# Attention output divided by a shuffle, weight shift in the first group, and two queues for the first loads

## The chip, the cores and the metric

One core of a Trainium2 chip runs the whole program in one launch. The metric is the device time of one execution in microseconds (us). The kernel before was run three times: 1817.16 us in the median, from 1812.55 to 1822.8. Profiles are of one execution each.

## The reference

64 images of 3x224x224 are cut into 14x14 patches of 16x16 (196 tokens an image, 768 numbers each). All is float32.

```
h = patches(x) @ W.T + b                      # 64 x 196 x 192
a = layernorm(h)
q, k, v = a@wq.T+bq, a@wk.T+bk, a@wv.T+bv     # 12 heads of 16; q, k rotated on half the angles
h = h + (softmax(q k^T / 4) v) @ wo.T + bo
g = layernorm(h);  e = argmax(g @ Wg + bg)    # one of 4 experts per token
h = h + gelu(g @ W1[e] + b1[e]) @ W2[e] + b2[e]
```

## The kernel before

The program has two phases. Phase 1 does everything up to the choice of the expert, phase 2 the experts, in 101 tiles of 128 tokens gathered by expert. The change is in phase 1.

Phase 1 works in 16 groups of four images (7 tiles of 112 tokens). Its bodies are a prologue (patches, q, k and v of group 0), "first" (group 0), 14 times "mid", "last" (group 15) and "tail". A body has four steps, one per image, and a step has twelve slots, one per head. Each engine runs through the same list of jobs in the same order; the lists are written out by hand as tables of (job, slot), lines 83 to 92. In each slot TensorE makes the scores of a head five slots ahead (L697, for the row maximum), the transposed scores of this head (L715, for the exponential), the jobs of the slot, and in slots 1, 5 and 9 the product of four heads' probabilities with v (L727) into o_bank. VectorE takes the row maximum (L1049), ScalarE the exponential (L905).

There are two score banks, so TensorE's scores of a head wait for the row maximum of two heads before (`max_made`). The transposed scores of slot n wait for the exponential of slot n-2 (`exp_made`). Three banks "work" go round among all other TensorE jobs, so each such job waits until the one three before it was read.

The output of attention: ScalarE copies o_bank to oT in slots 7, 11 and 2 of the next step (`read_o`, L813). oT is [128, 3, 196]: head 4q+j lies on partitions 32j to 32j+16, of which number 16 is the sum of the exponentials (v has a column of ones). In the next step TensorE turns oT, slots 3 and 4 (`trO`, L648), VectorE divides from the work bank, slots 3 and 6 (`divide`, L952 and L953), TensorE turns the result back in slot 8 (`trN`, L657), ScalarE copies it to onT (L813), and in slot 10 TensorE multiplies by wo (`wo_product`, L666), two matmuls of 96 or 97 rows a tile. VectorE adds it to h in slot 11 (L963). `negmax` (L1056 to L1059) puts the row maxima of the next image into bf16 pieces, TensorE turns them (`trM`, slot 9). For the next group, `make` jobs run patches (L587, L593), norm (L946), the turn trH (L608), the product qk (L618), POOL's rotation (L1263 to L1270) and the turn trQ (L629).

SP issues the loads: x tiles (L443), and `stack` (L495, L500), which stores the pieces of q and k to DRAM and loads them back as qst and kst, six loads each. In the body "first" it also loads W1 (`prepare_phase2`, L466 to L472). `shift_w1` (L803) and `add_shift` (L1193, L1194) subtract a mean from W1 in the slots 2 and 4 of the last group. Routing jobs (`hot`, `seen`, `route`, `place`) run in slots 10 and 11 of step 1 and 1 and 2 of step 2.

Of the kernel before, what the change touches and what calls it, by code (L numbers as in the profile page):

```python
# [141 lines left out]
def body_jobs(kind):  # L142
# [19 lines left out]
ADJUST_SLOTS = (2, 4)  # L162
WORK_JOBS = ("adjust", "patchA", "trH", "qk", "trQ", "V", "trO", "trN", "wo", "trM", "route")
# [98 lines left out]
def build(nc, xT, wtok, wqk, wv, wo, w1, b1, w2, btok, bqk, bv, bo, wg, bg, b2, rope_cos, rope_sin,  # L262
# [6 lines left out]
    with ExitStack() as whole:  # L269
# [27 lines left out]
        w1_loaded = sem("w1_loaded")  # L297
# [17 lines left out]
        with ExitStack() as ctx:  # L315
# [7 lines left out]
            wo_sb = s1("wo_sb", [KC + 1, 2, E])  # L323
# [34 lines left out]
            rden = s1("rden", [QC, 2, NH])  # L358
            on = s1("on", [QC, 2, E])
            onT = s1("onT", [KC + 1, 2, GT])  # L360
# [53 lines left out]
            rden_made = sem("rden_made")  # L414
# [17 lines left out]

            block = ctx.enter_context(nc.Block(no_gpsimd_drain=True))

            @block.sync
            def _(sp):
# [8 lines left out]
                for t in range(2):  # L445
# [3 lines left out]
                consts = [(ident, ident_in), (onT[0:KC, :, 0:2 * E], wqk), (onT[KC:KC + 1, 1, 0:2 * E], bqk),  # L449
                          (cos_in, rope_cos.rearrange("p t a d -> p (t a d)")),  # L450
                          (sin_in, rope_sin.rearrange("p t a d -> p (t a d)")), (wv_sb[0:KC], wv), (wv_sb[KC:KC + 1, 1, :], bv),
                          (wo_sb[0:KC], wo), (wo_sb[KC:KC + 1, 1, :], bo), (wg_sb, wg), (bg_sb, bg),
# [10 lines left out]
                def prepare_phase2(e):  # L463

                    low, high = w1[:, :, 0, :], w1[:, :, 1, :]
                    sp.dma_start(w1a_sb[0:KC, e, :], low[:, e, :]).then_inc(w1_loaded, 16)  # L466
                    sp.dma_start(w1a_sb[KC:128, e, :], high[0:128 - KC, e, :]).then_inc(w1_loaded, 16)
                    for f in range(2):
                        sp.dma_start(w1b_sb[64 * f:64 * f + 64, e, :],
                                     high[128 - KC:KC, e, f * HID // 2:(f + 1) * HID // 2]).then_inc(w1_loaded, 16)  # L470
                    row = (b1[0], low[0], low[64], high[128 - KC])[e]
                    sp.dma_start(shift_rows[NE * e:NE * e + NE], row).then_inc(w1_loaded, 16)  # L472
# [11 lines left out]
                def stack(group, f):  # L484
# [13 lines left out]
                    for n in range(NSPLIT):  # L498
                        for dst, q, which in ((qst, 0, Q_PARTS[n]), (kst, 1, K_PARTS[n])):
                            sp.dma_start(dst[n:SK:NSPLIT, f, :, :].rearrange("d h t -> d (h t)"),  # L500
                                         parts_d[f][which, q].rearrange("(d h) x -> d (h x)", d=HD)
                                         ).then_inc(stacked[f], 16)
# [68 lines left out]
            def _(pe):  # L571
# [72 lines left out]
                def trO(bd, i, c, image):  # L644
                    bank, written = begin(bd, i, "trO", c)
                    pe.wait_ge(o_read, (image + 1) * 3)
                    for q in range(3):
                        mm = pe.transpose(bank[0:QC, q * 128:(q + 1) * 128], oT[:, q, c * QC:(c + 1) * QC],  # L648
                                          ident[:, :])
                    mm.then_inc(written, 1)  # L650

                def trN(bd, i, image):
                    bank, written = begin(bd, i, "trN", 0)
                    wait_read(bd, i, "trO", 1)
                    for c in range(2):
                        for k in range(2):
                            mm = pe.transpose(bank[0:KC, c * TOK + k * QC:c * TOK + (k + 1) * QC],  # L657
                                              on[:, k, c * KC:(c + 1) * KC], ident[0:QC, 0:QC])
                    mm.then_inc(written, 1)

                def wo_product(bd, i, tiles, image):
                    bank, written = begin(bd, i, "wo", tiles)
                    wait_read(bd, i, "trN", 0)
                    for n, t in enumerate(tiles):
                        for c in range(2):
# [66 lines left out]
                def do_jobs(bd, i, slot, image):  # L732
                    for job, arg in bd.jobs(i, slot):
# [12 lines left out]
                        elif job == "trO":  # L746
                            trO(bd, i, arg, image - 1)
                        elif job == "trN":
                            trN(bd, i, image - 1)
# [9 lines left out]
                def run(bd):  # L759
                    groups_at[0] = bd.g  # L760
                    if bd.kind == "prologue":
                        for n in range(ROUNDS):
                            do_jobs(bd, 0, n, 0)
                            if n == FIRST_SCORES:
                                pe.wait_ge(consts_set, 2)
                                pe.wait_ge(pool_set, 5)
# [28 lines left out]
                def shift_w1(bd, i, n):  # L795
# [3 lines left out]
                    if n == 0:  # L799
                        pe.wait_ge(w1_loaded, 16 * 5 * NE)  # L800
# [10 lines left out]
            def _(act):  # L811
# [3 lines left out]
                def do_jobs(bd, i, slot, image):  # L815
                    for job, arg in bd.jobs(i, slot):
# [6 lines left out]
                        if job not in ("trH", "qk", "trQ", "V", "trN", "trM"):  # L823
# [27 lines left out]
                        elif job == "trN":  # L851
                            a = ((i - 1) % GI) * TOK
                            copy(onT[0:KC, :, a:a + TOK],
                                 bank[0:KC, 0:2 * TOK].rearrange("p (c t) -> p c t", c=2)).then_inc(read, 1)
# [15 lines left out]
                def read_o(image, q, before=None):  # L870
                    act.wait_ge(pv_written, image * NH + 4 * q + 4)
                    if before is not None:

                        b, n = before
                        act.wait_ge(work_written[b], n + 1)
                    copy(oT[:, q, :], o_bank[:, 0:TOK]).then_inc(o_read, 1)

                def run(bd):
                    if bd.kind == "prologue":
                        for n in range(ROUNDS):  # L880
                            do_jobs(bd, 0, n, 0)
                        do_jobs(bd, 1, 1, -1)
                        return
# [6 lines left out]
                    for i in range(GI):  # L890
                        image = bd.g * GI + i
                        start_up = bd.kind == "first" and i == 0
                        for slot in range(NH):
                            if slot == 2 and not start_up:
                                read_o(image - 1, 2)
                            if slot == 7:
                                read_o(image, 0, None if start_up else bd.bank(i, "trO", 1))
# [11 lines left out]

                all_bodies(act, run)  # L910

            @block.vector
            def _(dve):
# [35 lines left out]
                def divide(bd, i, c, image):  # L949
                    bank, read, n = reader(bd, i, "trO", c)  # L950
                    view = bank[0:QC, 0:3 * 128].rearrange("p (h d) -> p h d", d=32)
                    chain(dve.reciprocal(rden[:, c, :], view[:, :, HD]), rden_made, 2 * image + c + 1)  # L952
                    dve.tensor_tensor(on[:, c, :].rearrange("p (h d) -> p h d", d=HD), view[:, :, 0:HD],  # L953
                                      rden[:, c, :].unsqueeze(2).to_broadcast([QC, NH, HD]),
                                      ALU.mult).then_inc(read, 1)
# [118 lines left out]
                def do_jobs(bd, i, slot, image, late=None):  # L1074

                    for job, arg in bd.jobs(i, slot):
# [14 lines left out]
                        elif job == "divide":  # L1091
# [585 lines left out]
```

## Time and profile before

| | |
|---|---|
| median of three runs | 1817.16 us |
| profiled execution | 1813.55 us |
| its span | 1811.7 us |
| TensorE (PE) busy | 1673.9 us, 92% |
| VectorE (DVE) busy | 1170.1 us, 65% |
| ScalarE (ACT) busy | 827.6 us, 46% |
| GpSimd (POOL) busy | 973.2 us, 54% |
| phase 1 ends, phase 2 begins | at about 1345 us |

The page of a profile gives busy times, the span in 40 slices with the clock that was granted to TensorE (PEclk, 1.00 is 2.4 GHz and 0.50 is 1.2 GHz), the queues, the costliest groups of instructions and the DMA issues. Idle time is put down to the instruction that released the waiting one ("<-"). A busy TensorE counts modelled ends, so the distance from start to start is read where it matters.

### The profile page before, as it was taken

Reading aid. Unit: us, or ns where it says so; the run is one execution under the profiler, and the core shown is the slowest. Engines: PE = TensorE matmul, PEld = TensorE weight load, DVE = VectorE, ACT = ScalarE, POOL = GpSimd, SP = SyncE. Lnnn points to the kernel's source line nnn. Section 1 sums busy time; section 2 is a strip of 40 time slices with the busy share of each in tenths; the row PEclk is TensorE's granted clock in tenths of the full one; section 3 lists DMA queues with packets and bytes.
Section 4 is the critical chain, followed back from the end, with each engine's and each line's share of the span. In section 5 each row is a group of like instructions: output and inputs, shape, how many; then the busy total and the mean of one; then the engine's idle time right before and its main releaser. Section 6 shows DMA issues by size and latency. Waiting matters only on the chain. (4 is left out here: it accounts for less than half of the span.)

```text
span 1811.7 us, 45445 instructions
## 1 busy us (share of the span) xinstructions
PE 1673.9 (92%) x14254; PEld 1384.4 (76%) x14255; DVE 1170.1 (65%) x3765; ACT 827.6 (46%) x1916; POOL 973.2 (54%) x1537
## 2 busy tenths in 40 slices
PE   6789999999999999999999999999939999999999
PEld 5567777777777777777787777776539999999998
DVE  4556777877777777777777777786444444444443
ACT  2345555555555555555555555554312222222222
POOL 5244655556565565655656455561235555555554
PEclk9889999999999999999999999996559999999999
DMA  5454544444344454444444444334011211111111
GB/s 151 107 143 115 126 106 112 124 98 125 101 108 130 93 127 109 109 123 98 123 105 112 110 110 121 89 85 117 1 34 43 44 44 42 45 40 44 43 44 37
DMA packets 170528, 164.78 MB, mean 91 GB/s; under 512 B 122278, under 2 KB 139138, under 8 KB 170362
## 3 DMA queue, kind: packets, MB, share of 16 engines
q1 hardware_dynamic: 153946, 142.33, 31.5%
q0 software_dynamic: 13344, 19.74, 3.9%
q8 instruction: 90, 1.47, 0.4%
q10 hardware_dynamic: 3072, 0.61, 0.2%
q14 instruction: 76, 0.62, 0.1%
HBM read 113.43 MB, written 48.82 MB: 90 GB/s over the span
## 5 line engine op out<-in xcount | busy, mean ns | idle before, releaser
L1049 DVE TENSOR_REDUCE nmax<-s_bank 98x2 f32<-98x392 f32 x768 | 421.0, 556 | 238.6 <-PE s_bank L697 226.2
L905 ACT ACTIVATE prob<-st_bank 98x392 f32<-98x392 f32 x768 | 380.7, 496 | 416.2 <-PE st_bank L715 399.6
L697 PE MATMUL s_bank<-kst,qst 96*98 96x196 bf16 x1536 | 270.2, 260 | 52.2 <-DVE nmax L1049 32.3
L697 PEld LDWEIGHTS s_bank<-kst,qst 96*98 96x98 bf16 x1536 | 161.8, 126 | 163.6 <-DVE nmax L1049 100.7
L715 PE MATMUL st_bank<-qst,kst 98*98 98x196 bf16 x1536 | 258.5, 256 | 1.3 <-ACT prob L905 0.8
L1549 ACT ACTIVATE hT<-h_bank 128x768 f32<-128x768 f32 x101 | 81.9, 811 | 337.7 <-PE h_bank L1507 327.4
L1277 POOL TENSOR_TENSOR qkT<-qkT,part 96x448 f32<-96x448 f32 x105 | 108.2, 1031 | 201.3 <-ACT part L813 201.3
L1515 PE MATMUL y_bank<-x_sb,hT 128*128 x1212 | 214.0, 327 | 0.6 <-DVE y L1588 0.6
L1515 PEld LDWEIGHTS y_bank<-x_sb,hT 128*128 128x128 f32 x1212 | 194.6, 190 | 1.3 <-issue 1.2
L983 DVE CUSTOM_DVE_ANT_0 junk<-h,wg_sb 112x192 bf16<-112x192 f32 x448 | 184.9, 448 | 0.3
L715 PEld LDWEIGHTS st_bank<-qst,kst 98*98 98x98 bf16 x1536 | 161.1, 128 | 28.9 <-issue 24.6
L727 PE MATMUL o_bank<-prob,v_sb 98*17 98x196 f32 x3072 | 176.4, 344 | 0.6 <-ACT prob L905 0.6
L618 PE MATMUL work<-wqk_sb,hnT 96*112 96x384 f32 x448 | 167.3, 496 | 5.5 <-ACT hnT L813 5.5
L1462 POOL DMA_INDIRECT out_dram<-y,out_idx x101 | 105.6, 1045 | 108.5 <-POOL out_idx L1457 81.5
L1566 DVE TENSOR_SCALAR xn<-got 128x192 f32<-128x192 f32 x202 | 70.9, 391 | 143.9 <-DMA got<-token_rows,row_idx 143.8
L1446 POOL DMA_INDIRECT got<-token_rows,row_idx x101 | 110.2, 1091 | 93.6 <-DVE hb L1571 54.6
L1502 PE MATMUL h_bank<-xnT,w1a_now 128*128 128x128 f32 x1212 | 153.2, 277 | 1.5 <-ACT xnT L1541 1.5
L1502 PEld LDWEIGHTS h_bank<-xnT,w1a_now 128*128 128x128 f32 x1212 | 149.5, 193 | 2.2 <-ACT xnT L1541 2.1
L587 PE MATMUL work<-wtok_sb,x_sb 128*112 128x192 f32 x672 | 131.1, 332 | 8.9 <-DMA btok_sb<-btok_dram 8.9
L1299 POOL DMA_INDIRECT expert_lists<-tok_now,place_i x112 | 110.9, 991 | 44.1 <-issue 33.1
L593 PE MATMUL work<-wtok_sb,x_sb 128*112 128x192 f32 x672 | 128.4, 327 | 0.0
L1284 POOL TENSOR_TENSOR part<-qkT,part 96x448 bf16<-96x448 f32 x105 | 108.6, 1035 | 29.1 <-ACT part L813 28.6
(133 smaller groups left out, 2924.6 us busy)
## 6 DMA issues: line engine op xcount, KB each, us to landing
x_sb<-xT_dram SPq DMA_DIRECT2D x112, 336.0 KB, 3.6
parts<-part SPq DMA_DIRECT2D x384, 73.5 KB, 2.8
qst<-parts SPq DMA_DIRECT2D x384, 73.5 KB, 2.3
kst<-parts SPq DMA_DIRECT2D x384, 73.5 KB, 2.3
token_rows<-h SPq DMA_DIRECT2D x16, 594.1 KB, 4.7
x_sb<-w_dram SPq DMA_DIRECT2D x4, 576.0 KB, 6.1
qst<-nT ACTq DMA_DIRECT2D x128, 4.6 KB
expert_lists<-tok_now,place_i POOLq DMA_INDIRECT x112
```

The source lines that it names most:

```text
L587: pe.matmul(bank[0:TP, 0:E], x_sb[:, t, j, :], wtok_sb[:, j, :], start=(j == 0), stop=False)
L593: mm = pe.matmul(bank[0:TP, 0:E], x_sb[:, t, j, :], wtok_sb[:, j, :], start=(j == 0), stop=(j == PJ - 1))
L618: mm = pe.matmul(bank[0:TP, 0:2 * E], hnT[0:KC + c, c, t * TP:(t + 1) * TP], wqk_sb[0:KC + c, c, :], start=(c == 0), stop=(c == 1))
L697: mm = pe.matmul(s_bank[hd % S_BANKS][0:QC, k * TOK:(k + 1) * TOK], qst[0:SK, f, s, k * QC:(k + 1) * QC], kst[0:SK, f, s, :], start=True, ...
L715: mm = pe.matmul(st_bank[hd % 2][0:QC, k * TOK:(k + 1) * TOK], kst[:, i, s, k * QC:(k + 1) * QC], qst[:, i, s, :], start=True, stop=True)
L727: mm = pe.matmul(o_bank[32 * q:32 * q + HD + 1, 0:TOK], v_sb[:, par, 2 * i + k, hd, :], prob[:, prob_of(i, hd), k, :], start=(k == 0), sto ...
L905: act.activation(prob[:, prob_of(i, slot), :, :], st_bank[slot % 2][0:QC, 0:2 * TOK].rearrange("p (k t) -> p k t", k=2), ACT.Exp, scale=fl ...
L983: ins = dve.tensor_tensor_reduce(junk[:, e, :], h2[:, par, t, 0:E], wg_sb[:, e, :], 1.0, 0.0, ALU.mult, ALU.add, logit[:, e, t:t + 1])
L1049: dve.tensor_reduce(nmax[:, :, stack_of(hd)], s_bank[hd % S_BANKS][0:QC, 0:2 * TOK].rearrange("p (k t) -> p k t", k=2), AX.X, ALU.max, neg ...
L1299: pool.indirect_dma_start(out=list_d, out_offset=bass.IndirectOffsetOnAxis(ap=place_i[:, par, t:t + 1].bitcast(U32), axis=0), in_=tok_now[ ...
L1502: pe.matmul(h_bank[par][:, f, k * FT:(k + 1) * FT], w1a_now[:, par, j * 128:(j + 1) * 128], xnT[:, par, 0, :], start=(k == 0), stop=False)
L1515: mm = pe.matmul(y_bank[:, 0:E], hT[:, par, j, :], w2_sb[:, bass.ds(e, 1), j, :].rearrange("p e n -> p (e n)"), start=(j == 0), stop=(j == ...
```

## The change

The divide no longer turns oT. VectorE copies the sum of each head over its 32 partitions with a stream shuffle, takes the reciprocal of the whole [128, 3, 196] tile, and multiplies oT by it into onT, in slots 3, 6 and 7. wo is laid out to match: three pieces of 128 rows with zeros between the heads, cleared by VectorE and loaded by 13 DMAs that ScalarE issues at the start; the bias stands on the row where the sum divided by itself gives one. The output product has three matmuls a tile. ScalarE's copy of the first quarter of an image's output (slot 7) waits until the image before is multiplied (`on_made`). The weight shift moves from the last group to the first, with its loads: two products in step 1, two in step 2, four in step 3, with a semaphore per expert. The routing jobs stand in slots 9, 10, 0 and 1, and the gate's products of step 1 in slots 0, 1, 5 and 8. The first three images' k pieces are loaded by ScalarE's queue while SP loads q.

```diff
-FINISH = (("trO", 0, 3), ("trO", 1, 4), ("divide", 0, 3), ("divide", 1, 6), ("trN", 0, 8))
+FINISH = (("finish", 0, 3), ("finish", 1, 6), ("finish", 2, 7))
-D_SLOTS = ((1, 5, 8, 9), (1, 5, 8, 9), (8, 9), (1, 5, 8, 9))
-ROUTE = ((1, "hot", 10), (1, "seen", 11), (2, "route", 1), (2, "place", 2))
+D_SLOTS = ((1, 5, 8, 9), (0, 1, 5, 8), (8, 9), (1, 5, 8, 9))
+ROUTE = ((1, "hot", 9), (1, "seen", 10), (2, "route", 0), (2, "place", 1))
...
-        if last:
-            jobs += [(slot, "adjust", 2 * i + f) for f, slot in enumerate(ADJUST_SLOTS)]
+        if first:
+            jobs += [(slot, "adjust", sum(map(len, ADJUST[:i])) + n) for n, slot in enumerate(ADJUST[i])]
...
-ADJUST_SLOTS = (2, 4)
+ADJUST = ((), (2, 6), (2, 6), (1, 4, 6, 9))
...
+            def stack_loads(eng, f, q):
+                dst, order = ((qst, Q_PARTS), (kst, K_PARTS))[q]
+                for n in range(NSPLIT):
+                    eng.dma_start(dst[n:SK:NSPLIT, f, :, :].rearrange("d h t -> d (h t)"),
+                                  parts_d[f][order[n], q].rearrange("(d h) x -> d (h x)", d=HD)
+                                  ).then_inc(stacked[f], 16)
...
+                    stack_loads(sp, f, 0)
+                    if not (isinstance(group, int) and group == 0 and f < GI - 1):
+                        stack_loads(sp, f, 1)
...
                     for n, t in enumerate(tiles):
-                        for c in range(2):
-                            mm = pe.matmul(bank[0:TP, n * E:(n + 1) * E], onT[0:KC + c, c, t * TP:(t + 1) * TP],
-                                           wo_sb[0:KC + c, c, :], start=(c == 0), stop=(c == 1))
+                        for c in range(NH // QUAD):
+                            mm = pe.matmul(bank[0:TP, n * E:(n + 1) * E], onT[:, c, t * TP:(t + 1) * TP],
+                                           wo_sb[:, c, :], start=(c == 0), stop=(c == NH // QUAD - 1))
...
+                def first_k(f):
+                    act.wait_ge(parts_out[f], PARTS_INC)
+                    stack_loads(act, f, 1)
...
                     act.wait_ge(pv_written, image * NH + 4 * q + 4)
-                    if before is not None:
-                        b, n = before
-                        act.wait_ge(work_written[b], n + 1)
+                    if q == 0:
+                        wait(act, on_made, image)
                     copy(oT[:, q, :], o_bank[:, 0:TOK]).then_inc(o_read, 1)
...
                         for n in range(ROUNDS):
                             do_jobs(bd, 0, n, 0)
+                            if n == NT:
+                                first_k(0)
+                        first_k(1)
                         do_jobs(bd, 1, 1, -1)
+                        first_k(2)
...
+                def finish(i, image, part):
+                    a = (i - 1) % GI * TOK
+                    if part == 0:
+                        dve.wait_ge(o_read, (image + 1) * 3)
+                        dve.stream_shuffle(den[:, :, :].rearrange("p q t -> p (q t)"),
+                                           oT[:, :, :].rearrange("p q t -> p (q t)"), [HD] * 32).then_inc(den_made, 1)
+                    elif part == 1:
+                        dve.wait_ge(den_made, 2 * image + 1)
+                        dve.reciprocal(den[:, :, :], den[:, :, :]).then_inc(den_made, 1)
+                    else:
+                        dve.wait_ge(den_made, 2 * image + 2)
+                        dve.tensor_tensor(onT[:, :, a:a + TOK], oT[:, :, :], den[:, :, :], ALU.mult).then_inc(on_made, 1)
```

## Rows read from the trace of the kernel before

**Rows 1.** Windows: length, busy us of each engine (instructions), PEclk, DMA, GB/s; one group.

```profile
694.15:770.91 76.76, 72.48 (x652) 57.63 (x651) 58.00 (x194) 43.94 (x108) 44.26 (x72) 1.00 0.47 114
```

**Rows 2.** Timeline of TensorE, step 2 of that group: start, us, instruction.

```profile
738.48 0.49 PE L648 MATMUL work<-ident,oT 128*98 128x128 f32 x3
738.81 0.33 PE L697 MATMUL s_bank<-kst,qst 96*98 96x196 bf16 x2
...
742.63 0.50 PE L657 MATMUL work<-ident,on 98*96 98x98 f32 x4
742.97 0.33 PE L697 MATMUL s_bank<-kst,qst 96*98 96x196 bf16 x2
743.14 0.33 PE L715 MATMUL st_bank<-qst,kst 98*98 98x196 bf16 x2
...
745.20 0.56 PE L629 MATMUL work<-ident,qk 112*96 112x112 f32 x4
...
746.89 1.47 PE L666 MATMUL work<-wo_sb,onT 96*112 96x192 f32 x8
748.20 0.33 PE L697 MATMUL s_bank<-kst,qst 96*98 96x196 bf16 x2
```

**Rows 3.** Timeline of VectorE, the same step.

```profile
741.43 0.23 DVE L952 RECIPROCAL rden<-work 98x12 f32<-98x12 f32 x1
...
741.96 0.17 DVE L1056 CAST nparts<-nmax 98x24 bf16<-98x24 f32 x1
...
742.67 0.57 DVE L1049 TENSOR_REDUCE nmax<-s_bank 98x2 f32<-98x392 f32 x1
```

**Rows 4.** Timeline of ScalarE, the same step.

```profile
741.22 0.33 ACT L813 ACTIVATE oT<-o_bank 128x196 f32<-128x196 f32 x1
741.43 0.50 ACT L905 ACTIVATE prob<-st_bank 98x392 f32<-98x392 f32 x1
742.30 0.49 ACT L813 ACTIVATE qk<-work 112x384 f32<-112x384 f32 x1 [0.37 <-PE work L618]
```

**Rows 5.** Groups by line: out<-in, count, busy us, mean ns, idle before.

```profile
L952 DVE RECIPROCAL rden<-work 98x12 f32<-98x12 f32 x128 | 28.4, 222 | 1.9 <-PE work L648 1.8
L1057 DVE TENSOR_TENSOR nrest<-nmax,nparts 98x24 f32<-98x24 f32 x64 | 11.7, 183 | 2.2
L1193 DVE TENSOR_TENSOR w1a_sb<-w1a_sb,work 128x384 f32<-128x384 f32 x8 | 4.4, 553 | 10.2 <-PE work L803 10.2
L1030 DVE TENSOR_TENSOR start<-work,places 112x4 f32<-112x4 f32 x16 | 2.4, 152 | 1.1 <-PE work L684 1.1
```

**Rows 6.** Timelines of TensorE and VectorE, step 3.

```profile
756.86 0.37 PE L697 MATMUL s_bank<-kst,qst 96*98 96x196 bf16 x2
...
761.83 0.33 PE L715 MATMUL st_bank<-qst,kst 98*98 98x196 bf16 x2
...
758.70 0.21 DVE L952 RECIPROCAL rden<-work 98x12 f32<-98x12 f32 x1
```

**Rows 7.** Timeline of TensorE and a window of four us, near the start.

```profile
32.37 0.37 PE L608 MATMUL work<-ident,hn 112*96 112x112 f32 x2 [2.04 <-DVE hn L946]
...
32.00:36.00 4.00, 3.63 (x11) 2.24 (x12) 3.08 (x12) 1.42 (x3) 1.95 (x6) 0.58 0.02 4
```

**Rows 8.** TensorE's longest wait in the first group, its window, and SP's issues.

```profile
122.71 0.56 PE L697 MATMUL s_bank<-kst,qst 96*98 96x196 bf16 x2 [6.90 <-DMA kst<-parts]
...
118.10:131.80 13.70, 9.09 (x47) 6.20 (x48) 2.78 (x11) 3.86 (x10) 1.44 (x3) 0.51 0.67 166
...
78.41 0.59 SPq L500 DMA_DIRECT2D kst<-parts  x1
79.18 3.83 SPq L495 DMA_DIRECT2D parts<-part  x6
```

**Rows 9.** Timeline of TensorE, the last group: shift products at either clock.

```profile
1232.56 0.91 PE L803 MATMUL work<-shift_rows,shift_of 16*128 16x384 f32 x2
...
1251.20 1.65 PE L803 MATMUL work<-shift_rows,shift_of 16*128 16x384 f32 x2
```

More of the change, by code:

```diff
@@ L161 @@
 FIRST_SCORES = NT + 1
-ADJUST_SLOTS = (2, 4)
-WORK_JOBS = ("adjust", "patchA", "trH", "qk", "trQ", "V", "trO", "trN", "wo", "trM", "route")
+ADJUST = ((), (2, 6), (2, 6), (1, 4, 6, 9))
+WORK_JOBS = ("adjust", "patchA", "trH", "qk", "trQ", "V", "wo", "trM", "route")
 WORK_BANKS = 3
@@ L296, in build @@
         loaded2 = sem("loaded2")
-        w1_loaded = sem("w1_loaded")
+        w1_loaded = [sem(f"w1_loaded{e}") for e in range(NE)]
         table_step = sem("table_step")
@@ L413, in build @@
             o_read = sem("o_read")
-            rden_made = sem("rden_made")
+            den_made = sem("den_made")
+            on_made = sem("on_made")
+            wo_cleared = sem("wo_cleared")
+            wo_loaded = sem("wo_loaded")
             stats2_made = sem("stats2_made")
@@ L465, in prepare_phase2 @@
                     low, high = w1[:, :, 0, :], w1[:, :, 1, :]
[L466 to L472, printed above, removed]
+                    for r, row in enumerate((b1[0], low[0], low[64], high[128 - KC]) if e == 0 else ()):
+                        sp.dma_start(shift_rows[NE * r:NE * r + NE], row).then_inc(w1_loaded[0], 16)
+                    for x in {0: (0,), 1: (1,), 2: (2, 3), 3: ()}[e]:
+                        sp.dma_start(w1a_sb[0:KC, x, :], low[:, x, :]).then_inc(w1_loaded[x], 16)
+                        sp.dma_start(w1a_sb[KC:128, x, :], high[0:128 - KC, x, :]).then_inc(w1_loaded[x], 16)
+                        for f in range(2):
+                            sp.dma_start(w1b_sb[64 * f:64 * f + 64, x, :],
+                                         high[128 - KC:KC, x, f * HID // 2:(f + 1) * HID // 2]
+                                         ).then_inc(w1_loaded[x], 16)
                     if e == 0:
@@ L642, in v_product @@
                     mm.then_inc(written, 1)
[L644 to L654, printed above, removed]
-                    for c in range(2):
[L656 to L659, printed above, removed]
                 def wo_product(bd, i, tiles, image):
                     bank, written = begin(bd, i, "wo", tiles)
-                    wait_read(bd, i, "trN", 0)
+                    if bd.kind == "first":
+                        pe.wait_ge(wo_loaded, 16 * (NH + 1))
+                    pe.wait_ge(on_made, image + 1)
                     for n, t in enumerate(tiles):
-                        for c in range(2):
-                            mm = pe.matmul(bank[0:TP, n * E:(n + 1) * E], onT[0:KC + c, c, t * TP:(t + 1) * TP],
-                                           wo_sb[0:KC + c, c, :], start=(c == 0), stop=(c == 1))
+                        for c in range(NH // QUAD):
+                            mm = pe.matmul(bank[0:TP, n * E:(n + 1) * E], onT[:, c, t * TP:(t + 1) * TP],
+                                           wo_sb[:, c, :], start=(c == 0), stop=(c == NH // QUAD - 1))
                     mm.then_inc(written, 1)
@@ L822, in do_jobs @@
                             copy(parts[1][:, :, arg * TP:(arg + 1) * TP], qkT[:, :, :]).then_inc(mid_made, 1)
-                        if job not in ("trH", "qk", "trQ", "V", "trN", "trM"):
+                        if job not in ("trH", "qk", "trQ", "V", "trM"):
                             continue
@@ L896, in run @@
                             if slot == 7:
-                                read_o(image, 0, None if start_up else bd.bank(i, "trO", 1))
+                                read_o(image, 0)
                             if slot == 11:
@@ L908, in run @@
                             do_jobs(bd, i, slot, image)
+                act.wait_ge(wo_cleared, 1)
+                for hd in range(NH):
+                    p = 32 * (hd % QUAD)
+                    act.dma_start(wo_sb[p:p + HD, hd // QUAD, :],
+                                  wo[hd % HC * HD:hd % HC * HD + HD, hd // HC, :]).then_inc(wo_loaded, 16)
+                act.dma_start(wo_sb[HD:HD + 1, 0, :], bo).then_inc(wo_loaded, 16)
                 all_bodies(act, run)
@@ L1090, in do_jobs @@
                             first_low(bd, arg)
-                        elif job == "divide":
-                            divide(bd, i, arg, image - 1)
+                        elif job == "finish":
+                            finish(i, image - 1, arg)
                         elif job == "add":
@@ L1188, in add_shift @@
                     e, f = n // 2, n % 2
[L1189 to L1190 removed]
+                    if f == 0:
+                        dve.wait_ge(w1_loaded[e], 16 * (4 if e else 8))
                     bank, read, _ = reader(bd, i, "adjust", n)
```

44 lines of the change are left out of this document (10 added, 34 removed).

## The prediction

> **What bounds the kernel now.** The page's 40 slices and a table of windows come first: in a steady group of four images (76.76 us) TensorE is busy 72.48 us at full clock, VectorE 58.00, ScalarE 43.94 [rows 1]. TensorE sets the pace, and each us taken from it counts only if what it waits for keeps up. So the second view is the order in time on the three engines around the place where the divide is moved, in the image that starts at 731 us, slots 5 to 10 [rows 2 to 4]. There TensorE runs almost without a gap, VectorE finishes its slot-7 work as TensorE needs it, and ScalarE's exponential of slot 7 (start 741.43) is followed at 743.14 by the scores_T of slot 9, which waits for it by the code (`exp_made`, one head back). Third are the groups by line, for durations [rows 5], and last the start of the program and the last group [rows 7 to 9]. All times are of the profiled execution: span 1811.7, run 1813.55, 3.6 below the median of the runs shown (1817.16).
>
> **The divide: what leaves and what comes.** TensorE loses the turns: per image twice three turns of 0.33 each (738.48 to 738.81) and four of 0.34 (742.63 to 742.97), 1.00 us [rows 2]. The output product gets a third matmul per tile: four matmuls take 746.89 to 748.20, so 0.33 each, 7 more per group, 2.3 us. Net 4.0 - 2.3 = 1.7 us less per group. That is the gain if nothing else moves.
> VectorE loses two pairs of reciprocal and multiply, 0.53 each (741.43 to 741.96) [rows 3]. It gets three operations on 128x588 f32. Shuffle and multiply: from 24 elements in 183 ns and 384 in 553 the slope is 1.03 ns an element, so 588 cost 0.16 + 0.60 = 0.76 us each [rows 5]. The reciprocal isn't in the trace at this size. Twelve elements take 222 ns, where the line above gives 171, and a PSUM operation of 4 elements (152) continued to 12 gives 160: the extra is 51 to 62 ns for 12, so 4.3 to 5.2 ns an element on top of 1.03. That makes 588 x 5.3 to 6.2 + 0.16 = 3.3 to 3.8 us. The bounds: 0.76 if the extra is a fixed cost, and 588/12 x 222 ns = 10.9 if all of the 222 goes with the elements; nearest are the two slopes, and I take 3.6 us.
> As a side check, the Trainium skill ("VectorE: DVE Perf Modes", the 8-slice pipeline) says that a reciprocal runs an iterative divide with a repeat count of 8. Read as 8 cycles an element at the page's 0.96 GHz, an estimate from it is 4.9 us, 1.3 more than mine, which would put the whole time some 75 us higher; the 222 ns for twelve elements is below what eight cycles each on top of 152 would give (252), so the row speaks for less.
>
> **Where it falls: a new wait.** The division is one loop through one buffer. ScalarE reads image n's first heads into oT in slot 7, in front of its exponential of slot 7, and now waits there for `on_made`: image n-1's multiply, which VectorE has in slot 7 too, behind the row maximum of head 11, the norm, the reciprocal (slot 6) and the three steps of negmax. Queued behind ScalarE's wait: exp(7), the copy of qk (then POOL's rotation, then the turn trQ on TensorE), and through exp(7) scores_T of slot 9 with all that follows it on TensorE. Worked on rows 3: reciprocal from 741.43 to 745.06; negmax 0.71 (741.96 to 742.67), 745.77; multiply 0.76, 746.5. ScalarE: the copy and the next exponential start 0.21 apart (741.22, 741.43), the exponential lasts 0.50 [rows 4]: ready 747.3. Scores_T of slot 9 stood at 743.14, and without the 0.34 of turns could be at 742.8: a stall of 4.5 us. Then trQ: the qk copy started 742.30 and trQ 745.20, 2.90 later; the copy now starts 747.15, trQ at 750.05, 4.85 late. Two more output matmuls, +0.65: 5.5. The trO turns are gone, -0.66, and the small waits on VectorE before slot 6 shrink by some 0.2: +4.6 us per image in three steps of four. In the fourth step a product for V already stands in that gap: s(1,11) there is at 756.86 and scores_T of slot 9 at 761.83 [rows 6]. VectorE's reciprocal starts at 758.70, so the same chain ends 764.6, +2.8, then +0.65 - 0.66: +2.7. A group gets 3 x 4.6 + 2.7 - 0.3 (step 1 has one tile) = 16.2; 61 of 64 images behave so, 15.25 groups: **+247 us**. VectorE in total gets 4 x (0.76 + 3.6 + 0.76 - 1.06) = 16.3 on 58.0, 74.3 in a group that now lasts 93: it isn't full, it is late.
>
> **Clock.** TensorE's granted clock fell to the lower level (1.2 GHz) after it stood idle: 2.04 us idle before 32.37, 0.58 for 32 to 36 [rows 7]; 6.90 idle before 122.71, 0.51 over 118.1 to 131.8, though busy for 9.09 of 13.7 [rows 8]. A stall of 4.5 us in each image lies between. Nothing lost if the clock holds; if it stays low through slots 9 and 10 (5.5 us of work at full rate) it costs 5.5, less the 1 us that trQ waits anyway. I take about a third, 1.6 per image over 60 images: **+95 us**, bounds 0 and 270.
>
> **First k loads on ScalarE's queue, w1 in fewer places.** In the first group TensorE waits 6.90 us for kst of the next group's first image, and then works 9.1 us at half clock, 4.5 lost [rows 8]. SP is what is late: it issues the stores and loads of one image right behind those of the one before. Three times six k loads of 0.6 leave it, 11 us. With them the loads end well before 115: -6.9 - 4.5 = **-11 us**. ScalarE gets the same 11 us at 46 to 71 us, where it delays copies of the last start tiles by about 2 us, which the earlier landing gives back; I take 0, bounds -3 and +4. The 13 loads of wo are issued before ScalarE's first work and cost nothing.
>
> **Weight shift.** Eight products leave the last group, six of them at half clock, 1.65 us each, two at 0.91: -11.7 us [rows 9]. They enter the first group at 0.91 each: +7.3, and VectorE's 16 adds of 0.55 (8.8 us) [rows 5] lie in its free time there. **-4 us**, bounds -11 (covered wholly) and +5. The routing product and places one slot or two earlier: same instructions, 0, bounds -3 and +3.
>
> **The sum.** 1813.5 + 247 + 95 - 11 - 4 = 2140; the median's 3.6 are within its error: **2140 us**. Its own range is 2080 to 2230.
>
> **Rivals.** *The clock holds.* All else as above, no 95: 2045. For it: the steady group holds 1.00 with 4.3 us of idle time in small pieces [rows 1]; against it: one wait of 2.04 was enough [rows 7].
> *The reciprocal is slower still, or the half clock lasts the whole of each following slot.* +1.3 x 61, or the clock's upper bound: 2220 to 2315.
> *The reciprocal is one element a cycle.* 0.76: the multiply ends at 743.65, exp(7) at 744.35, +1.3 at scores_T; trQ 2.0 late; with +0.65 - 0.66 - 0.3, +1.7 in three steps; in the fourth the V product covers it, -0.1. Group +5, +76 - 15: 1875. Against it: the 222 ns.
> *Faster.* If ScalarE's wait were met in time, only the 1.7 us per group would be left: -26 - 15, 1772. That needs the multiply over by 741.9, before VectorE has even done negmax (742.67, rows 3 as they stand); it decides at slot 7, and the order of the code speaks against it.
>
> **Chances.** Forecast 0.42, clock holds 0.25, slower still 0.13, one element a cycle 0.12, faster 0.06, and 0.02 that gains and losses cancel. Half a per cent is about what a measurement here can tell from no change: faster 0.06, within it 0.02, slower 0.92. The range of 8 in 10 is 1860 to 2310; it leaves out the faster case, part of the cheap-reciprocal case, and the far end above.
>
> **What will show it.** RECIPROCAL 128x588 at 3.3 to 3.8 us a piece. In the waits: ScalarE's oT or prob on VectorE's onT, some 3 to 4 us an image; TensorE's st_bank on ScalarE's prob, 4 to 5 us in slot 9. Steps of 23 to 26 us in place of 19.2. PEclk below 9 through the middle slices if the clock term is real, 9s if not. No wait for kst near 115 us. No shift products in the last group. I'm wrong if VectorE's multiply ends before ScalarE asks for it, or if the reciprocal takes under 1 us.

## The result and the profile after

The changed kernel takes 2230.69 us in the median of four runs (2223.72 to 2237.13); the kernel before, run beside it, 1817.3. The ratio is 1.2273, 95% interval 1.2219 to 1.2327. The profiled execution took 2227.31 us, its span is 2225.5.

From the page: busy time, share of the span and instructions; then three rows of the 40 slices.

```profile
span 2225.5 us, 44371 instructions
PE 1838.9 (83%) x13838; PEld 1468.0 (66%) x13839; DVE 1393.1 (63%) x3765; ACT 812.8 (37%) x1852; POOL 976.0 (44%) x1537
...
PE   6788888887878888878787888887875499999999
...
PEclk9888888888888888888888888888887699999999
```

The row of the clock in the kernel before:

```profile
PEclk9889999999999999999999999996559999999999
```

TensorE executes 416 instructions fewer than before and is busy 165 us longer. The row of the clock says why: PEclk reads 8 in 29 slices of phase 1, from the second on, where it read 9 from the fourth slice nearly to the end of that phase. Phase 2 (the last eight or nine slices) is as before. One window of a group, which answers [rows 1] and has its columns, and two smaller ones, of its step 2:

```profile
917.90:1024.00 106.10, 86.45 (x624) 64.94 (x623) 71.47 (x194) 42.63 (x103) 44.20 (x71) 0.82 0.34 81
927.50:932.40 4.90, 0.37 (x5) 0.17 (x3) 4.83 (x9) 0.80 (x3) 0.00 (x0) 0.85 0.48 119
932.40:943.10 10.70, 10.38 (x53) 7.19 (x54) 3.18 (x10) 4.34 (x12) 4.92 (x9) 0.59 0.32 91
```

The timelines of VectorE, ScalarE and TensorE there (start, us, engine, instruction, wait before it) answer [rows 2 to 4].

```profile
926.55 3.82 DVE L959 RECIPROCAL den<-den 128x588 f32<-128x588 f32 x1
930.28 0.12 DVE L1063 CAST nparts<-nmax 98x24 bf16<-98x24 f32 x1
...
930.74 0.76 DVE L962 TENSOR_TENSOR onT<-oT,den 128x588 f32<-128x588 f32 x1
...
931.60 0.33 ACT L805 ACTIVATE oT<-o_bank 128x196 f32<-128x196 f32 x1 [5.39 <-DVE onT L962]
931.83 0.49 ACT L900 ACTIVATE prob<-st_bank 98x392 f32<-98x392 f32 x1
932.21 0.49 ACT L805 ACTIVATE qk<-work 112x384 f32<-112x384 f32 x1
...
932.38 0.56 PE L711 MATMUL st_bank<-qst,kst 98*98 98x196 bf16 x2 [4.53 <-ACT prob L900]
...
933.63 1.53 PE L723 MATMUL o_bank<-prob,v_sb 98*17 98x196 f32 x16
935.09 0.56 PE L711 MATMUL st_bank<-qst,kst 98*98 98x196 bf16 x2
935.45 0.95 PE L640 MATMUL work<-ident,qk 112*96 112x112 f32 x4
936.19 2.77 PE L629 MATMUL work<-wqk_sb,hnT 96*112 96x384 f32 x4
938.75 3.30 PE L662 MATMUL work<-wo_sb,onT 128*112 128x192 f32 x12
```

Read it in order. VectorE starts the reciprocal at 926.55 and is over with the multiply at 931.5. ScalarE stood 5.39 us at its oT copy for that (`on_made`). Its exponential of slot 7 comes behind, and TensorE, which had nothing left in front of scores_T of slot 9, stood 4.53 us. That is the forecast chain, link by link. In the fourth step of a group, where the forecast had 2.8, the wait is 2.86. Then comes the second half: the products of one output quarter (L723), 0.88 us at full clock, take 1.53, qk (L629) 2.77 where full clock gives 1.47, and the last of the three windows, behind the wait, has a granted clock of 0.59. In the one of the wait TensorE did 0.37 us of work in 4.9.

The group of 76.8 us has become 106.1. Against a group of 74.3 with the old divide (first experiment), TensorE's idle time rises from 2.2 us to 19.7 and its busy time from 72.1 to 86.5.

The waits of the whole program (engine, line, what was waited for: total us, times, longest):

```profile
ACT oT L805 <- DVE onT L962: 344.9, 63, 7.8
...
PE st_bank L711 <- ACT prob L900: 264.4, 69, 5.3
PE s_bank L693 <- DVE nmax L1056: 34.7, 73, 1.9
```

Over the span TensorE's idle time (span less busy) grows by 249 us (386.6 for 137.8), and these 264.4 are more than all of it. The waits for the row maximum are what they were (32.3 before).

### The profile page after: what moved, and what is told of

Read it like the earlier page. It is cut to its first block and busy times, and to the rows that moved or that the text cites. A ratio compares the mean times of both kernels' runs of the same rounds, so it can differ in the third digit from the quotient of the medians.

```text
span 2225.5 us, 44371 instructions
## 1 busy us (share of the span) xinstructions
PE 1838.9 (83%) x13838; PEld 1468.0 (66%) x13839; DVE 1393.1 (63%) x3765; ACT 812.8 (37%) x1852; POOL 976.0 (44%) x1537
## 5 line engine op out<-in xcount | busy, mean ns | idle before, releaser
L711 PE MATMUL st_bank<-qst,kst 98*98 98x196 bf16 x1536 | 276.0, 269 | 264.4 <-ACT prob L900 264.4
L693 PE MATMUL s_bank<-kst,qst 96*98 96x196 bf16 x1536 | 279.0, 267 | 39.2 <-DVE nmax L1056 34.7
L1269 POOL TENSOR_TENSOR rot<-qk,sin_sb 112x192 f32<-112x192 f32 x112 | 65.9, 588 | 409.5 <-ACT qk L805 409.5
L959 DVE RECIPROCAL den<-den 128x588 f32<-128x588 f32 x64 | 244.5, 3820 | 0.0
L629 PE MATMUL work<-wqk_sb,hnT 96*112 96x384 f32 x448 | 214.1, 611 | 5.3 <-ACT hnT L805 5.3
L723 PE MATMUL o_bank<-prob,v_sb 98*17 98x196 f32 x3072 | 209.6, 396 | 0.6 <-ACT prob L900 0.6
L805 ACT ACTIVATE oT<-o_bank 128x196 f32<-128x196 f32 x192 | 63.8, 332 | 370.1 <-DVE onT L962 344.9
L990 DVE CUSTOM_DVE_ANT_0 junk<-h,wg_sb 112x192 bf16<-112x192 f32 x448 | 170.9, 418 | 0.2
L662 PEld LDWEIGHTS work<-wo_sb,onT 128*112 128x112 f32 x672 | 145.9, 228 | 32.2 <-issue 25.9
L662 PE MATMUL work<-wo_sb,onT 128*112 128x192 f32 x672 | 154.3, 389 | 6.5 <-DVE onT L962 6.5
L1468 POOL DMA_INDIRECT out_dram<-y,out_idx x101 | 105.5, 1045 | 109.2 <-POOL out_idx L1463 82.4
```

Source lines behind the costliest of these rows:

```text
L629: mm = pe.matmul(bank[0:TP, 0:2 * E], hnT[0:KC + c, c, t * TP:(t + 1) * TP], wqk_sb[0:KC + c, c, :], start=(c == 0), stop=(c == 1))
L662: mm = pe.matmul(bank[0:TP, n * E:(n + 1) * E], onT[:, c, t * TP:(t + 1) * TP], wo_sb[:, c, :], start=(c == 0), stop=(c == NH // QUAD - 1))
L693: mm = pe.matmul(s_bank[hd % S_BANKS][0:QC, k * TOK:(k + 1) * TOK], qst[0:SK, f, s, k * QC:(k + 1) * QC], kst[0:SK, f, s, :], start=True, ...
L711: mm = pe.matmul(st_bank[hd % 2][0:QC, k * TOK:(k + 1) * TOK], kst[:, i, s, k * QC:(k + 1) * QC], qst[:, i, s, :], start=True, stop=True)
L723: mm = pe.matmul(o_bank[32 * q:32 * q + HD + 1, 0:TOK], v_sb[:, par, 2 * i + k, hd, :], prob[:, prob_of(i, hd), k, :], start=(k == 0), sto ...
L959: dve.reciprocal(den[:, :, :], den[:, :, :]).then_inc(den_made, 1)
```

## The experiments

### The old divide, the other three parts kept

```diff
-FINISH = (("finish", 0, 3), ("finish", 1, 6), ("finish", 2, 7))
+FINISH = (("trO", 0, 3), ("trO", 1, 4), ("divide", 0, 3), ("divide", 1, 6), ("trN", 0, 8))
```

with the turns, the two-piece wo and ScalarE's old wait as before.

> The change with its divide part undone: turns, small reciprocals and two output matmuls a tile as before, the other three parts (first k loads on ScalarE's queue, weight shift in the first group, routing jobs earlier) kept. Theory of the new wait: all of the loss hangs on the divide, so this runs in 1795 to 1808 us, the sum of the small parts (-15 on 1813.5), steps of the middle groups back at 19.2 us, clock at 1.00 there, no wait for kst near 115 us. Rival, the loss comes from the earlier routing and gate jobs or from the loads on ScalarE: over 1850 us.

Measured: 1758.59 us (1755.47 to 1761.55, six runs), ratio to before 0.9691 [0.9662, 0.9719]. So the divide costs 2230.7 - 1758.6 = 472 us, and the other parts bring 57, not the 15 of the forecast. The run is 36 us below the range given. It is also the fastest kernel of this study. Its window and, behind the dots, its last group with the tail; then the same of the kernel before:

```profile
792.30:866.60 74.30, 72.12 (x652) 57.69 (x651) 57.02 (x193) 43.82 (x108) 44.29 (x71) 1.00 0.45 115
...
1164.20:1231.80 67.60, 59.94 (x554) 46.04 (x553) 50.80 (x178) 36.63 (x89) 27.42 (x41) 0.94 0.46 118
1231.80:1267.40 35.60, 22.67 (x210) 17.07 (x210) 21.79 (x106) 13.31 (x33) 10.28 (x13) 0.79 0.07 19
```

```profile
1194.80:1275.00 80.20, 74.51 (x558) 52.63 (x557) 56.38 (x186) 36.90 (x88) 27.09 (x41) 0.79 0.37 97
1275.00:1325.60 50.60, 39.28 (x213) 25.12 (x212) 25.49 (x113) 13.13 (x31) 10.21 (x13) 0.50 0.05 13
```

A middle group is 2.4 us shorter than before (74.3 for 76.7), and the last group with what follows it (both are divided at the same instruction, the cast of the place) 103.2 us for 130.8.

### The three small parts, each alone on the kernel before

Routing and gate slots:

```diff
-D_SLOTS = ((1, 5, 8, 9), (1, 5, 8, 9), (8, 9), (1, 5, 8, 9))
-ROUTE = ((1, "hot", 10), (1, "seen", 11), (2, "route", 1), (2, "place", 2))
+D_SLOTS = ((1, 5, 8, 9), (0, 1, 5, 8), (8, 9), (1, 5, 8, 9))
+ROUTE = ((1, "hot", 9), (1, "seen", 10), (2, "route", 0), (2, "place", 1))
```

> The kernel before with only the routing jobs and the gate's products of step 1 moved to their new slots. With the divide undone, the middle groups take 74.3 us in place of 76.8. If these slots are the cause (the product of the routing no longer stands behind in slot 1 of step 2, where the turn trO waited 1.1 us on VectorE), this runs 13 to 16 groups x 2.4 us faster: 1780 to 1790 us. If the gain of 2.4 a group comes from elsewhere, 1813 to 1820 us.

Weight shift in the first group:

```diff
-ADJUST_SLOTS = (2, 4)
+ADJUST = ((), (2, 6), (2, 6), (1, 4, 6, 9))
```

> The kernel before with only the weight shift and its loads in the first group. By the sum of the prediction -4 us. By the run with the divide undone, in which the last group takes 67.5 in place of 80.2 us and the end after it 15 us less, at a clock of mostly 1.00 before 1250 us in place of 0.50: -20 to -30 us, 1787 to 1797, because without the eight products of 16 rows TensorE's clock holds in most of the last group. If the clock there falls anyway, 1803 to 1812.

First k loads on ScalarE's queue:

```diff
+                        first_k(1)
...
+                        first_k(2)
```

> The kernel before with only the first three images' k pieces on ScalarE's queue. By the prediction the wait of 6.9 us for kst at 115 us goes, with 4.5 us of half clock: -11 us, 1800 to 1806. If the wait goes but ScalarE's 11 us of issuing put the start as far back: 1811 to 1820.

| alone | median us (range, runs) | ratio [95%] | ratio as us |
|---|---|---|---|
| routing, gate | 1786.64 (1780.16 to 1786.98, 5) | 0.9835 [0.980, 0.987] | -30 |
| weight shift | 1802.82 (1799.87 to 1811.03, 11) | 0.9938 [0.9916, 0.9961] | -11 |
| first k loads | 1805.43 (1798.91 to 1814.81, 12) | 0.9951 [0.9926, 0.9976] | -9 |
| all three | 1758.59 (1755.47 to 1761.55, 6) | 0.9691 [0.9662, 0.9719] | -56 |

The last column is (ratio - 1) times 1815. The three add up to 50, within their errors of the 56 together. The routing came in the range given for it, the shift between its two ranges, just under the upper one, the k loads in the lower of theirs.

**Routing.** This was forecast as nothing. The profile of before shows what the move takes away. VectorE and GpSimd first, then TensorE, in step 2 of a middle group, and TensorE's waits of this kind in the whole program:

```profile
734.37 0.17 DVE L1039 TENSOR_SCALAR tok_now<-tok_now 112x7 int32<-112x7 int32 x1
734.44 1.03 POOL L1277 TENSOR_TENSOR qkT<-qkT,part 96x448 f32<-96x448 f32 x1 [2.04 <-ACT part L813]
734.58 0.92 DVE L1040 CAST place_i<-place 112x7 int32<-112x7 f32 x1
735.41 0.34 DVE L926 TENSOR_TENSOR h<-work,btok_sb 112x192 f32<-112x192 f32 x1
...
730.83 0.37 PE L697 MATMUL s_bank<-kst,qst 96*98 96x196 bf16 x2 [0.88 <-DVE nmax L1049]
735.81 0.54 PE L648 MATMUL work<-ident,oT 128*98 128x128 f32 x3 [1.14 <-DVE h L926]
...
PE work L648 <- DVE h L926: 15.9, 14, 1.1
```

With the move the cast is over sooner, and the same turn of oT shows no wait (its start is 0.17 behind the scores_T before it, as in any gapless pair):

```profile
792.20 0.17 DVE L1040 CAST place_i<-place 112x7 int32<-112x7 f32 x1
...
793.23 0.33 PE L715 MATMUL st_bank<-qst,kst 98*98 98x196 bf16 x2
793.40 0.49 PE L648 MATMUL work<-ident,oT 128*98 128x128 f32 x3
```

The seven routing operations on VectorE held back its add h, which frees a work bank, and TensorE's turn waited for that bank. One wait of 1.14 us per group goes, and the other at 730.83 shrinks from 0.88 to 0.32; so 1.7 of the 2.4 us per group have rows. The waits for h are gone from the whole program with the move. The run also moves the gate's products of step 1, and no run has one without the other. The cast of 7 numbers took 0.92 us, as long as GpSimd's operation beside it ran (it ends at 735.47, the cast at 735.50); its median over 16 casts is 0.91 before and 0.17 after the move. The Trainium skill ("Trainium Architecture — The Big Picture", "What this means for kernel authors") says that VectorE and GpSimd share a port pair of SBUF and that it is an exclusive lock; these rows look like it, though no run here varied that alone.

**Weight shift.** -4 was forecast, from -11.7 in the last group and +7.3 in the first. In the profile alone both are larger: the first group's cast comes 21.0 us later (218.2 us for 197.2), and from the last group's beginning to the cast of the tail it takes 103.8 us for 130.8, so 27 less. The first group has this row, and a clock of 0.81 over the 60 us behind it:

```profile
101.82 1.64 PE L806 MATMUL work<-shift_rows,shift_of 16*128 16x384 f32 x2 [9.00 <-DMA w1b_sb<-w_dram]
```

```profile
100.00:160.00 60.00, 54.35 (x369) 38.50 (x369) 36.04 (x101) 25.67 (x61) 22.55 (x39) 0.81 0.48 127
```

With all three parts this wait isn't there, and the first group's cast comes at 194.8. The k loads that left SP's queue are a likely reason, since SP issues the w1b loads behind them; that isn't shown, as no run has those two parts only.

**First k loads.** The cast of group 0 comes at 189.2 for 197.2, 8 us sooner, and the 6.90 us wait of [rows 8] is gone. The scores of image 1 that wait for kst start 2.7 us later at the beginning (70.05 for 67.30), probably since ScalarE, which now issues these loads, does its copies later.

### Is it the reciprocal, the loop through one buffer, or the clock?

**No reciprocal.** It is replaced by a product of the tile with itself, so that the division isn't computed.

```diff
-                        dve.reciprocal(den[:, :, :], den[:, :, :]).then_inc(den_made, 1)
+                        dve.tensor_tensor(den[:, :, :], den[:, :, :], den[:, :, :], ALU.mult).then_inc(den_made, 1)
```

> The change with the reciprocal replaced by a product of the same 128x588 tile with itself (one element a cycle, about 0.76 us in place of 3.82); the output is not divided rightly, only the time counts. Theory of the new wait: ScalarE still waits in slot 7 for the multiply, but 3.1 us less; scores_T of slot 9 about 1.3 us late in three steps of four, the clock stays at 1.00, 1850 to 1890 us. Rival, only the length of the reciprocal matters and the wait itself is free: 1775 to 1800 us. Rival, VectorE's load counts and not its length in one piece: about 2230 minus 64 x 3.06, 2035 us.

Measured: 1984.84 us (1982.83 to 1986.51, four runs), ratio 1.0939 [1.0899, 1.0980]; 95 us above the range that my theory gave, and 50 below the 2035 for VectorE's load. So only 246 of the 472 us go with the 3.06 us per image by which the operation is shorter (0.76 for 3.82), that is 3.8 us per image. TensorE's rows in one image, then the window of a group:

```profile
854.12 0.37 PE L711 MATMUL st_bank<-qst,kst 98*98 98x196 bf16 x2 [1.61 <-ACT prob L900]
...
856.85 0.85 PE L640 MATMUL work<-ident,qk 112*96 112x112 f32 x4 [0.76 <-POOL qk L1276]
857.49 2.77 PE L629 MATMUL work<-wqk_sb,hnT 96*112 96x384 f32 x4
```

```profile
844.50:933.30 88.80, 79.32 (x626) 60.80 (x625) 59.83 (x194) 42.79 (x104) 44.94 (x71) 0.90 0.40 97
```

The wait fell to 1.61 us, where the sum gave 1.3, but behind waits of 1.61 and 0.76 qk still runs at half clock (2.77). TensorE has no more work in a group than with the turns (1.7 us less by the forecast), yet it is busy 79.3 us for 72.1: 7 to 9 us of clock per group, where I had put none.

**Two oT buffers.** ScalarE waits for the image two before.

```diff
-            oT = s1("oT", [128, 3, TOK])
+            oT = s1("oT", [128, 2, 3, TOK])
...
-                        wait(act, on_made, image)
+                        wait(act, on_made, image - 1)
```

> The change with two oT buffers used in turn, so that ScalarE's copy in slot 7 waits for the multiply of two images before and never stands. The reciprocal keeps its length and slot. If ScalarE's wait is what costs, 1800 to 1850 us. If VectorE's late row maximum and negmax behind the reciprocal are as late for TensorE as the exponential was (trM needs negmax at 745.8 and the scores of slot 9 the row maximum at 747.0, in the times worked out before), TensorE's stall only moves from scores_T to trM and the scores: 4.1 in place of 4.5 us, and the rotation behind the qk copy comes free: 2050 to 2180 us.

Measured: 2098.41 us (2085.39 to 2109.29, four runs), ratio 1.1577 [1.1514, 1.1640]. TensorE's waits:

```profile
PE work L671 <- DVE nparts L1066: 163.2, 63, 3.6
```

It lies in the range given for a stall that only moves. The wait for the exponential is gone with the loop, to be replaced at once by another: trM of slot 9 waits for `negmax`, which stands behind the reciprocal on VectorE. That the single buffer is what costs is thus true in part only: it costs 132 us, and 340 remain without it. The operation itself, 3.82 us in one piece on an engine from which TensorE wants something every slot, is enough to stop it.

**Three pieces.** Two buffers, and the reciprocal in three pieces of 196 columns in slots 4, 6 and 8, the multiply in slot 9.

```diff
-FINISH = (("finish", 0, 3), ("finish", 1, 6), ("finish", 2, 7))
+FINISH = (("finish", 0, 3), ("finish", 1, 4), ("finish", 2, 6), ("finish", 3, 8), ("finish", 4, 9))
```

> The change with two oT buffers and the reciprocal in three pieces of 196 columns in slots 4, 6 and 8, the multiply in slot 9. VectorE does the same work (some 1.3 us a piece, 3.9 an image). If it is the length in one piece in front of negmax and the row maxima that costs, TensorE waits almost nowhere: groups of 75 to 79 us, the clock at 1.00, 1760 to 1830 us in all. If VectorE's sum (71.5 us a group) is what bounds: groups over 85 us, 1900 us or more.

Measured: 1973.2 us (1964.01 to 1989.15, four runs), ratio 1.0867 [1.0802, 1.0931]: not the 1760 to 1830 of my theory, but in the range that I had given for VectorE's sum as the bound (1900 or more). The pieces did what they should, the wait shrank, and the clock fell all the same:

```profile
813.59 1.37 DVE L960 RECIPROCAL den<-den 128x196 f32<-128x196 f32 x1
...
815.80 0.25 PE L671 MATMUL work<-identb,nparts 98*24 98x98 bf16 x2 [1.27 <-DVE nparts L1067]
```

```profile
700.00:1100.00 400.00, 354.91 (x2871) 270.95 (x2863) 327.99 (x929) 202.42 (x471) 206.27 (x326) 0.92 0.40 100
```

Two groups of this one run tell the clock's part from the waits' part. In most groups the clock fell, in one it held:

```profile
660.00:742.38 82.38, 71.84 (x626) 55.84 (x625) 72.09 (x201) 44.04 (x104) 46.21 (x71) 1.00 0.40 96
828.56:917.16 88.60, 79.22 (x626) 60.37 (x625) 70.74 (x201) 44.37 (x104) 45.49 (x71) 0.90 0.38 98
```

The same 626 matmuls with 10.5 and 9.4 us of idle time take 82.4 and 88.6 us, so the clock is worth 6.2 us a group here. The other 8.1 above the 74.3 of the old divide are there at full clock: TensorE is idle 8.4 us longer. VectorE's sum by itself isn't the bound of the 88.6, as the same work went into 82.4.

**More work for TensorE.** The changed kernel, with the qk product of slot 7 issued four times into the same bank. It stands in front of the wait and needs nothing that waits.

```diff
-                    for c in range(2):
+                    again = 3 if bd.kind != "prologue" and t in (0, 2, 4, 6) else 0
+                    for c in [0, 1] * (1 + again):
```

> The change with the qk product of slot 7 issued four times over in place of once in every step after the start (same result, 3.9 us more work for TensorE per image at full clock), in the time in which it would stand idle. If the falling clock costs what the windows of the changed kernel say, TensorE stays at 1.00 in the middle and the kernel gets faster in spite of the extra work: 2050 to 2110 us. If the clock follows something else, or the extra products come on the path: 2230 to 2400 us.

Measured: 2122.34 us (2114.53 to 2126.55, four runs), ratio 1.1685 [1.1638, 1.1733]; 12 us above the range that I gave, and 108 us faster than the changed kernel although TensorE has 48 matmuls more per group, some 15.5 us at full clock (16 of them take 5.35, 4 take 1.47). Where nothing was lost but waiting time, filling a wait could at best leave the time as it was. TensorE's waits and a window:

```profile
PE st_bank L712 <- ACT prob L901: 52.1, 55, 5.3
```

```profile
700.00:1100.00 400.00, 368.06 (x2747) 270.48 (x2746) 295.68 (x794) 175.87 (x425) 179.63 (x290) 0.97 0.38 90
```

The clock in the same 400 us is 0.97; it is 0.83 in the changed kernel:

```profile
700.00:1100.00 400.00, 325.29 (x2352) 245.71 (x2351) 270.66 (x728) 162.81 (x389) 165.00 (x266) 0.83 0.34 83
```

With the two groups of the three pieces, this is the plainest evidence for the clock's part. The clock cost the changed kernel at least these 108 us.

**The same for the kernel without reciprocal, and for the three pieces.** The qk product twice in three steps of four, 12 matmuls more per group, 3.9 us.

```diff
-                    for c in range(2):
+                    again = 1 if bd.kind != "prologue" and t in (0, 2, 4) else 0
+                    for c in [0, 1] * (1 + again):
```

> The change with a product in place of the reciprocal (so the division is left out), and the qk product of slot 7 issued twice in three steps of four: 1.3 us of extra work where TensorE stood 1.5 us. If the half clock behind that wait is the rest of what this form loses (groups of 88.8 us, of which 1.8 to 2 us a step are waits), the clock goes to 1.00 and the groups to 78 to 81 us: 1830 to 1865 us. If the clock falls for another reason (fewer turns, the third output matmul), the extra work comes on top: 1985 to 2040 us.

> Two oT buffers, the reciprocal in three pieces in slots 4, 6 and 8, and the qk product of slot 7 issued twice in three steps of four. Without it TensorE waits 1.3 us for negmax and 0.7 us for a row maximum in slot 9, its clock is 0.92, groups take 88.8 us. If those waits cost through the clock: groups of 77 to 82 us, 1800 to 1880 us. If VectorE's 75 us a group bound it: no change, 1960 to 2000 us.

Measured: 1881.26 us without the reciprocal (1873.33 to 1881.85, four runs), ratio 1.0347 [1.0316, 1.0377]; 1909.96 us for the three pieces (1905.47 to 1910.23, four runs), ratio 1.0510 [1.0487, 1.0534]. Both lie above their ranges, by 16 and 30 us, and well below those of the rivals (1985 and 1960 at least). Windows, first a group and the middle of the kernel without reciprocal, then the middle of the three pieces:

```profile
818.00:899.80 81.80, 75.45 (x639) 58.08 (x638) 59.53 (x193) 42.48 (x104) 44.71 (x72) 1.00 0.41 105
...
700.00:1100.00 400.00, 369.28 (x3116) 284.36 (x3115) 291.16 (x944) 206.94 (x500) 218.37 (x346) 1.00 0.43 106
```

```profile
700.00:1100.00 400.00, 362.96 (x3051) 279.08 (x3044) 352.55 (x961) 207.84 (x493) 220.20 (x339) 0.99 0.42 103
```

With 1.3 us more work in three images of four, the group without reciprocal shrinks from 88.8 to 81.8 us, and the clock holds at 1.00. But 81.8 is still 7.5 above the 74.3 of the old divide: TensorE is busy 3.3 us longer (of the 3.9 of filler) and idle 4.2 us longer (6.4 for 2.2). So no repair of the new divide that was tried came near the old one. In the best of those that do divide (1909.96) VectorE is busy 353 of 400 us and TensorE still waits.

## Why the prediction was right in its direction and where it was off

2140 was forecast with 1860 to 2310 around it, and 2231 came, a hair above the sum's own range of 2080 to 2230. The mechanism of the wait holds; the clock's size and the small parts were wrong, and these errors have opposite signs.

- **The reciprocal.** 3.6 us forecast, 3.3 to 3.8 as the two slopes; 3.82 measured, at the end of the range [rows 5]. From 196 to 588 columns it grows by (3.82 - 1.37)/392 = 6.3 ns an element. The estimate from the Trainium skill ("VectorE: DVE Perf Modes", the 8-slice pipeline) was 4.9; the measurement decides, and it is nearer to the row. Shuffle 0.81 and multiply 0.76, as computed (0.76).
- **The wait.** 4.5 us forecast at scores_T of slot 9, 4.53 measured; 16.2 us of delay per group forecast, with the changed work in it, and TensorE's waits there are 63.5 us between 700 and 1100, in some 3.75 groups: 16.9, or 15.2 less the 1.7 of work. This term, +247, stands; in the whole program the waits are 264.4.
- **The clock: the step that failed.** I took 1.6 us per image, 95 in all, a third of the bound, and gave no reason for the third. The rows were waits of 2.04 and 6.90 [rows 7, 8], on either side of the 4.5, and both had dropped the clock; so they spoke for all images. Measured: the changed kernel's TensorE is busy 86.45 us in a group, the old divide's 72.12 minus 1.7 for the changed work; some 16 us a group, 4 an image. Over 15.25 groups that is about 245, inside the bound of 270 and two and a half times what I put in the sum. Counted from the 71.84 of the group of three pieces that kept its clock it is 14.6 a group, 223 in all. A part was swallowed by trQ's wait, as I expected: TensorE hardly waits there in the changed kernel (3.3 us in the whole program), and 35.3 us in the one with filler.
- **Routing: 0 forecast, within 3 either way; -30 measured.** The step "same instructions, 0" failed: it priced the jobs and not the release of a bank behind them. The rows that show it (the cast of 0.92, the wait of 1.14 for h) were in the trace of before, in the one step that I had read for the divide, but a few us ahead of the stretch.
- **Weight shift: -4 forecast, -11 measured alone,** between -15 and -7. The end of phase 1 gives 27 us where I counted only the products (11.7): without them the last group and the tail run less long at half clock (0.79 and 0.50 before, 0.94 and 0.79 in the run with the old divide). What it costs in the first group was more too (21, for 7.3), for a load that I hadn't looked at.
- **First k loads: -11 forecast, -9 measured,** from -14 to -4.
- **The turns.** 1.7 us per group saved was worked out; it isn't shown. No run has the new divide without its waits, and where the clock held TensorE was busy 71.84 us for 72.12, which is 0.3 less.

The sum by measured terms: 1813.5 - 58 (all small parts, in the profiled executions 1811.7 to 1753.8) + 15.25 x (16.9 + 16 - 1.7) = 2231, and 2227 was the profiled run. The 16 - 1.7 are together the growth of the busy time of one group (14.3), however it is divided between them. The same three numbers make one group: 74.3 + 16.9 + 16 - 1.7 = 105.5; the casts of the changed kernel lie 102.3 to 108.3 apart in the middle. Against the forecast's 2140 that is 149 more for the clock, 15 less for the waits net of the turns, and 43 more saved by the small parts. Errors of opposite sign partly hid one another, and that the forecast came within 91 us is in part luck.

The rivals. "The clock holds", 2045, fell: 0.83. "One element a cycle", 1875, fell by the reciprocal's row, and had it been true its time would have been 1985, since there too the clock goes. "Slower still", 2220 to 2315, is the case in whose range the time fell, and its second half is what happened: the clock at nearly its upper bound, with a reciprocal as forecast. It had a chance of 0.13, and [rows 7, 8] would have carried more. Of the signs named ahead, these came: st_bank's wait of 4.5 us in slot 9, no wait for kst near 115, no shift products in the last group, and PEclk under 9. Two came larger than named: steps of 25.6 to 27.1 us (a quarter of a group) instead of 23 to 26, and 344.9 us of ScalarE's waits for onT, 5.5 an image instead of 3 to 4; the reciprocal's 3.82 is at the edge of its range.

## What to carry to other kernels

An elementwise operation that is long in one piece on a shared engine costs what everyone behind it waits, and here the pauses cost nearly as much again at TensorE's lower clock (16.9 us of waits a group, 15 to 16 of clock); count both, and count the second in full where the profile shows that such pauses drop the clock. Removing turns from an engine with 4 us of slack a group, to put 3.8 us of reciprocal per image on the engine that feeds it, could not pay: it bought at most 1.7 us, and the group grew by 31.8 (106.1 for 74.3). When a job is moved "for free", read the waits of the slot that it leaves: a 0.2 us job there can be holding a buffer for which the bounding engine waits in each round.

## What the runs showed of the hardware

- Pauses of 1.61 and 0.76 us one after the other (no reciprocal), or of 1.27 and 0.69 us (three pieces), were followed by half clock for the qk product behind (2.77 and 2.76 us for 1.47), where I had expected 1.00. The clock doesn't follow from the pauses alone: in the three pieces 1.27 and 0.34 us at 711 were followed by a qk product of 1.46, the same two at 793 by one of 2.77. The filled kernels held 1.00 and 0.99, with pauses of 0.32 and 0.77 us in the one and of 0.71 and 0.34 in the other.
- Redundant matmuls ahead of the pause made two kernels faster by 108 and 104 us, and the third by 63.
- A reciprocal of f32 on VectorE in SBUF: 128x196 in 1.37 us, 128x588 in 3.82; product and stream shuffle of 128x588 in 0.76 and 0.81.
- A VectorE cast of seven numbers a partition took 0.92 us beside a GpSimd operation of 1.03 us, and 0.17 us without one.
